# Causal mask of the score maxima: added by TensorE into PSUM instead of by VectorE while it reads

**Profiler page.** The page is one execution under the profiler, slowest core; times in us unless marked ns, Lnnn a source line. Parts: engine busy times, 40 slices in busy tenths (PEclk is TensorE's granted clock), DMA queues, the critical chain, the costliest instruction groups (busy, mean ns, idle before and its releaser), DMA issues.

```text
span 1311.4 us, 23762 instructions
## 1 busy us (share of the span) xinstructions
PE 1265.2 (96%) x8056; PEld 766.6 (58%) x8056; DVE 1018.5 (78%) x3140; ACT 828.7 (63%) x1235; POOL 741.0 (57%) x885
## 2 busy tenths in 40 slices
PE   8999999999999999999999999999999999999998
PEld 5454544454444455666666666666666666666666
DVE  4787888878777877877787778788778778778775
ACT  2466676676766666666667666666666666666653
POOL 5154465655655546665655655655655655655553
PEclk9899999999998999999999999999999999999999
DMA  5322333434333231101301300210110110110012
GB/s 143 122 83 81 98 117 105 130 95 148 104 127 120 74 109 52 45 22 60 89 25 45 100 30 21 67 39 21 53 53 21 51 55 21 46 36 21 28 33 71
DMA packets 57755, 90.63 MB, mean 69 GB/s; under 512 B 12315, under 2 KB 23616, under 8 KB 57634
## 3 DMA queue, kind: packets, MB, share of 16 engines
q1 hardware_dynamic: 56482, 88.58, 21.7%
q10 hardware_dynamic: 1152, 0.52, 0.2%
HBM read 43.66 MB, written 44.30 MB: 67 GB/s over the span
## 4 chain that ended last, share of the span: by engine, by line
PE 57%; DVE 2%; ACT 2%; POOL 1%; issue 0%; DVEq 0%
PE bank L1688 7%; PE bank_pair L130 6%; PE bank_pair L155 6%; PE bank_pair L1677 4%; PE bank L1677 4%; PE bank L1689 4%; PE bank L1690 4%; PE bank_pair L1678 4%; PE bank_pair L1679 4%; PE bank L1679 4%; PE bank L1678 4%; PE bank_pair L137 1%; DVE bank_pair L165 1%; DVE a_h L1499 1%; DVE a_h L1505 1%; PE bank_pair L1647 1%
## 5 line engine op out<-in xcount | busy, mean ns | idle before, releaser
L165 DVE CUSTOM_DVE_ANT_0 bank_pair<-bank_pair,mask 128x512 f32<-128x512 f32 (+3 forms) x1024 | 475.2, 519 | 71.4 <-PE bank_pair L130 71.1
L1313 POOL TENSOR_TENSOR a_h_lo<-a_h,a_h_hi 128x512 fp32r<-128x512 f32 x256 | 329.4, 1287 | 130.5 <-ACT a_h_hi L1411 126.1
L189 POOL TENSOR_SCALAR_AFFINE_SELECT E<-E 128x256 f32<-128x256 f32 (+1 forms) x384 | 195.0, 510 | 334.5 <-ACT E L1419 199.2
L1499 DVE SCALAR_TENSOR_TENSOR a_h<-a_h,bank_pair 128x512 f32<-128x512 f32 x256 | 175.7, 686 | 121.8 <-ACT a_h L1407 121.3
L1419 ACT ACTIVATE E<-bank_pair 128x1024 f32<-128x1024 f32 (+1 forms) x192 | 169.6, 883 | 116.7 <-PE bank_pair L137 116.7
L1411 ACT ACTIVATE a_h_hi<-a_h 128x512 fp32r<-128x512 f32 x256 | 161.7, 632 | 87.7 <-DVE a_h L1505 87.7
L788 ACT ACTIVATE E<-bank_pair 128x1024 f32<-128x1024 f32 (+1 forms) x192 | 168.2, 878 | 71.8 <-PE bank_pair L137 71.2
L130 PE MATMUL bank_pair<-st 24*128 24x512 f32 (+3 forms) x1024 | 197.4, 384 | 13.4 <-ACT E L788 4.8
L1407 ACT ACTIVATE a_h<-bank_pair 128x512 f32<-128x512 f32 x256 | 151.9, 593 | 72.7 <-PE bank_pair L1679 70.2
L1505 DVE TENSOR_TENSOR a_h<-a_h,bank 128x512 f32<-128x512 f32 x256 | 176.0, 688 | 27.4 <-DVE a_h L1499 0.9
L137 PE MATMUL bank_pair<-st 26*128 26x512 f32 (+3 forms) x1024 | 183.9, 391 | 2.4 <-DVE mx L165 2.3
(11 more groups left out here) (207 smaller groups left out, 2177.3 us busy)
## 6 DMA issues: line engine op xcount, KB each, us to landing
st<-stack_d SPq DMA_DIRECT2D x256, 96.0 KB
o_d<-O SPq DMA_DIRECT2D x63, 256.0 KB, 2.1
stack_d<-l_q_k_hi SPq DMA_DIRECT2D x56, 256.0 KB, 3.0
stack_d<-l_q_k_lo SPq DMA_DIRECT2D x28, 256.0 KB, 3.4
st<-ms SPq DMA_DIRECT2D x128, 8.0 KB
wst<-wg_in SPq DMA_DIRECT2D x8, 256.0 KB, 3.3
wst<-wu_in SPq DMA_DIRECT2D x8, 256.0 KB, 3.6
wst<-wd_in SPq DMA_DIRECT2D x8, 256.0 KB, 4.0
```

What stands on the lines that cost most here:

```text
L165: ins = nc.vector.tensor_tensor_reduce(part, part, mask[:, N - w:N], 1.0, NEG, ALU.add, ALU.max, mx[:, g % 2, NT - 1 - kb, PLANES * r + j: ...
L189: return nc.gpsimd.affine_select(out=part, in_=part, compare_op=ALU.is_ge, fill=0.0, base=0, pattern=pattern, channel_multiplier=-1)
L1313: nc.gpsimd.tensor_tensor(h_lo[:, q % RH, :], h[:, q % RH, :], h_hi[:, q % RH, :].bitcast(F32), ALU.subtract).then_inc(h_lo_ready, 1)
L1499: nc.vector.scalar_tensor_tensor(hq, hq, 1.0, g_bank[:, :], ALU.add, ALU.mult).then_inc(silu_ready, 1)
```

**Starting point.**

| | before |
|---|---|
| median of 3 runs | 1310.79 us (1310.74 to 1313.09) |
| the profiled execution | 1313.09 us, span of its records 1311.4 us |
| mean granted TensorE clock | 0.990 |
| busy in the span: TensorE, VectorE, ScalarE, GpSimd | 96%, 78%, 63%, 57% |
| 200 to 380 us (16 quads of the first stage): TensorE, VectorE, ScalarE, GpSimd busy | 167.26, 147.34, 121.82, 105.81 of 180 us |

**Computes.**

```python
# layer 1 attention; layer 0 is the same in structure (16 heads of 8, causal)
sim = einsum('bhid,bhjd->bhij', q, k)
sim = where(causal_mask, mask_value, sim)
m = max(sim, axis=-1, keepdims=True)
e = exp(sim - m)
out = einsum('bhij,bhjd->bhid', e, v) / (sum(e, -1) + eps)
# layer 1 feed-forward: for each of 8 experts
acc += (silu(x @ wg) * (x @ wu)) @ wd
```

**Change tried.** In the first stage the mask is no longer an operand of VectorE. After a unit's scores, TensorE multiplies the bf16 identity by the 128 diagonal columns of the mask and accumulates this into the diagonal block or blocks of each half (1 block of 128 columns or 2), so the scores in PSUM are already masked. VectorE then reads both halves of a block with one `tensor_reduce`, where it had one `tensor_tensor_reduce` for each half, and writes nothing back to PSUM. The numbers of `keep_warm` matmuls become smaller: 42 for four quads where there were 53.

```diff
-FILLERS = ((3, 3, 3, 2), (10, 3, 3, 1), (3, 3, 4, 3), (3, 3, 3, 3))
+FILLERS = ((2, 2, 2, 2), (10, 2, 2, 0), (2, 2, 4, 3), (2, 2, 2, 3))
@@ def maxima_of(g, n) (VectorE)
-                for r in range(HALVES):
-                    ins = maxima(nc, pair[:, r, :], mask, mx, g, n % 3, r, j)
+                for kb, col in UNITS[n % 3]:
+                    t = NT - 1 - kb
+                    out = mx[:, g % 2, t, :].rearrange("p (r j) -> p r j", j=PLANES)[:, :, j]
+                    ins = nc.vector.tensor_reduce(out, pair[:, :, col:col + width(kb)], AX.X, ALU.max)
                 ins.then_inc(S_used, 1)
@@ def scores_and_keys(g, n) (TensorE)
                     for r in range(HALVES):
                         if more and k < len(score_blocks):
-                            ins = scores(nc, pair_of("S", g + 1, n)[:, r, :], stacks[(g + 1) % STACKS], r, n // 3, score_blocks[k], True, True)
+                            scores(nc, pair_of("S", g + 1, n)[:, r, :], stacks[(g + 1) % STACKS], r, n // 3, score_blocks[k], k == 0, False)
                 if more:
+                    for r in range(HALVES):
+                        tiles = pair_of("S", g + 1, n)[:, r, :].rearrange("p (a c) -> p a c", c=P)
+                        diagonal = (tiles[:, 3:4, :], tiles[:, 0:4:3, :], tiles[:, 1:2, :])[n % 3]
+                        part = mask[:, N - P:N].unsqueeze(1).to_broadcast([P, len(score_blocks), P])
+                        ins = nc.tensor.matmul(diagonal, identb[:, :], part, start=False, stop=True)
                     ins.then_inc(S_ready, 1)
```

**Outcome.** The edit cost 0.52% of the run time.

| | before | after |
|---|---|---|
| median of 6 runs each | 1310.76 us (1308.87 to 1313.09) | 1316.34 us (1314.93 to 1319.42) |
| ratio after to before | | 1.0052, 95% interval 1.0035 to 1.0069 |
| profiled execution, span | 1311.4 us | 1315.7 us |
| mean granted TensorE clock | 0.990 | 0.994 |

The change makes the kernel 5.6 us slower by these medians; over all 39 executions of the kernel after that are on record the median is 1317.61 us (1314.57 to 1324.09). Views of the kernel after follow, first the stretch of the earlier trace rows (length, PE, PEld, DVE, ACT, POOL, granted clock, DMA share, GB/s); then, for the same stretch, the fillers of L144 as in the earlier trace rows, the new mask matmuls (L950) and the new reductions (L698), which stand for the earlier trace rows.

A forecast was written before the change was run, and what follows sets the result against it. The prediction took TensorE's own work plus its remaining waits to bound the first stage, with about 820 us of the second unchanged. It summed -29 + 37 - 16 to about -8 us, hence 1303 us, 8 times in 10 between 1285 and 1319.

The forecast's parts named there:

- That TensorE sets the pace: First stage: TensorE, busy 167.26 of 180 us against VectorE's 147.34, decides by its own work plus 12.7 us of waits.
- The fillers at 0.325 us each: First stage, TensorE: 11 fillers fewer a batch, 88 in all, at 54.59/168 = 0.325 us each, save about 29 us.
- The mask matmuls at 37 us: First stage, TensorE: 264 mask matmuls of 128 columns at 0.08 us and 132 of 256 at 0.12 add 37 us.
- The waits at -16 us: First stage: VectorE's maxima 1.2 us less a quad; 8 of TensorE's 12.7 us waits recovered, 16 to 17 us in all.
- The way it could end on the other side: First stage: waits are ScalarE's, mask matmul costs 0.13 us or more, VectorE returns some 12 us; 1321 us; slower 0.28.

**Why the prediction was wrong.**

The main cause of the loss is the mask matmuls' time on TensorE, which sets the pace of this stage. A quad is four heads of one batch, and the stage has 32. With the fillers (matmuls whose result nobody reads) and the reduction as in the kernel after, the mask matmuls make four quads 2.59 us longer (54.85 to 57.44 us, both at full clock), about 21 us for the stage. The other two parts return less than that.

The forecast was 1303 us, from -29 us for 88 fillers fewer, +37 us for the mask matmuls and -16 us for waits that a shorter reduction would return. The 1316.34 us measured lie inside its range of 1285 to 1319 us, but on the other side of the kernel before; that side had been given a chance of 0.28. At full clock, by the mean of four quads times eight:

| term | forecast | measured |
|---|---|---|
| 88 fillers fewer | -29 us | -9 us (58.61 to 57.44 us in four quads, beside the mask matmuls) |
| mask matmuls | +37 us | +18 to +21 us (56.74 to 59.03 in the kernel before; 54.85 to 57.44 in the kernel after) |
| shorter reduction | -16 us | -3 to -5 us (56.74 to 56.10; 59.03 to 58.61 beside the mask matmuls) |
| all three | -8 us | +5.6 us (56.74 to 57.44); also 5.6 us in the timed runs |

- **That TensorE sets the pace: right.** Its own order decides; VectorE lost 4 us of busy time in four quads (46.37 to 42.40), and the reduction alone made the whole kernel only 7.6 us faster.
- **The fillers at 0.325 us each: the step that failed first.** The forecast divided busy time by count. A filler's record lasts 0.4 us and its tail lies under the next matmul; by start times one filler more holds the order for 0.23 us. Eleven in four quads are then 2.5 us, not 3.6, and of these only 1.17 reached the length. With the old fillers put back into the kernel after, it took 1323.75 us for 1316.34: 7.4 us for all 88, or 6.0 when each is set against the kernel before as timed beside it. This term alone was over 20 us too large, more than the whole miss of 13 us.
- **The mask matmuls at 37 us: right in the order, too large on the path.** Slots of 0.09, 0.21 and 0.32 us a unit make about 1.25 us a quad, 41 us in all, near the forecast. But half was absorbed where TensorE waited anyway for ScalarE's exponentials and GpSimd's normalised input: a quad's second scores start 3.92 us after the quad's start without the mask matmuls ahead and 3.93 us with them. With the mask matmuls added alone, the matmuls' waits on ScalarE's exponentials fell from 4.5 to 2.4 us.
- **The waits at -16 us: too large.** The reduction itself was sized well: the maxima went from 98.19 to 79.54 us in a stretch of 180 us, some 1.4 us a quad where the forecast had 1.2. What failed is what it returns. The forecast took 8 of TensorE's 12.7 idle us in that stretch as VectorE's doing. It also called the stretch 16 quads where it holds 13, so the maxima were 7.7 us a quad and not 6.1, and by its own rule the stage would have got back 20 us, further off still. Named waits that VectorE's maxima and their negation end fell only from 8.9 to 4.7 us over 420 us, and the reduction alone returned 5 us in the stage at full clock.
- **The way it could end on the other side: half right.** It named ScalarE's waits, unchanged by a shorter reduction, and a dearer mask matmul. A quad's six pairs of mask matmuls held 1.25 us, 0.10 us a matmul and not 0.13. The waits on ScalarE indeed stayed (4.5 and 4.1 us). But the waits also swallowed part of the mask matmuls and of the fillers' return, so neither was worth its slots, and 1321 us was too dark.

What connects the errors is that both of TensorE's terms were priced as if no wait stood beside them. Here only about half of the time that was added to or removed from TensorE's order shows in the length of four quads at full clock: 1.17 of 2.5 us for the fillers, 2.59 of 5.0 for the mask matmuls, and for a second copy of these 1.63 of 3.7 us (0.12 us for each of four units and 0.22 for each of two, times four quads). The 5.0 and 3.7 us are estimates from the starts in one quad.

The fillers hide one more effect, for which the forecast had no term: the clock. With their number lowered in the kernel before, and nothing else, the kernel took 10.2 us longer than before, at a granted clock of 0.972 for 0.990. In the kernel after the mask matmuls keep TensorE busy in their place, and its clock is 0.994. So the clock did not cause the loss. The fewer fillers gained only where the mask matmuls were there. The mask matmuls alone cost the whole kernel 13.1 us rather than the 18 us of the eight groups, and in the profiled execution the clock is higher elsewhere: an early stretch goes from 0.94 to 1.00, and one late quad from 16.67 us at 0.80 to 15.09 us at 1.00. How the timed 5.6 us divide between the full-clock groups and such stretches was not isolated.

**What to carry to other kernels.**

Price a matmul in a full stream by the distance between starts with one more and one less of it, not by busy time over count. Then ask which waits inside the same repeat would absorb it: here only about half of each change reached the length. Moving work from VectorE to TensorE pays only if it returns more of TensorE's waits than the work adds to TensorE; here it returned 3 to 5 us for 18 to 21. Value filler matmuls together with the clock. And measure several repeats: one group of four quads gave 0.97 us where four groups gave 0.70.

**What the runs showed of the hardware.**

- Removing 88 idle-filling matmuls alone lost 10.2 us: single quads fell to a granted clock of 0.79 and took 15.99 us instead of 13.91, though at full clock the shorter list saved 0.24 us in the quad before.
- One `tensor_reduce` over two halves of 512 columns in PSUM took 1.22 us; two `tensor_tensor_reduce` with their reads of the accumulator took about 1.4 us in the kernel before (218.81 to 220.21 us of its trace). Over a whole quad the maxima went from 7.7 to 6.4 us, a saving of under a fifth with the same columns read.
- A matmul's record is longer than its place in the stream: a filler's lasts 0.40 us, and one more of them delays the next unit by 0.23 us.
